# Low part of the hidden state by a scan, and another order of products, sigmoids and waits in a recurrent loop

## The diff under test

The state's two parts become separate tensors with three elements to each of its values, of which the middle one is the value. `pace` holds tanh, o's sigmoid and 0; `h_hi` holds 0, the high part and -16. A scan computes state = a * state - b over three elements of each value: tanh * 16 (from the -16 and 0 before it, or from the scan's initial value), times o's sigmoid, less the high part, and that is the low part. There is one such scan for each half, with a count for each. The matmuls of f and g are put in another order, so that those of the first half of the outputs (m = 0) are finished after 16 matmuls and not after 20. ScalarE takes the tanh of the first half before o's sigmoid and that of the second half after it. On PE the wait for h stands before the wait for `gf_seeded`, and on VectorE the wait for `gf_ready` before that for `u_kept`. The whole h for the history is now formed after the low part.

```diff
@@ -20,8 +20,8 @@
 GATE_SCALE = W_SCALE * H_SCALE
 FAR = 1e30
 HIGH, LOW = 0, 1
-PARTS = ((HIGH, HIGH), (HIGH, LOW), (LOW, HIGH))
 NODE = 5
+TRIO = 3
 
 
 def build(nc, x, xt, condt, w_mod, w_gu, w_down, wk, wr, router, router_b, w1, b1, w2, b2, out):
@@ -118,11 +118,12 @@
         xp_o = sb("xp_o", [P, STEPS, W])
 
 
-        h16 = sb("h16", [P, 2, 2, KD, B], F16)
+
+        pace = sb("pace", [P, KD, B, TRIO])
+        h_hi = sb("h_hi", [P, 2, KD, B, TRIO], F16)
+        h_lo = sb("h_lo", [P, 2, KD, B, TRIO], F16)
         fold = sb("fold", [P, W, NODE, 2])
         cells = sb("cells", [P, W, NODE])
-        so = sb("so", [P, KD, B])
-        tc = sb("tc", [P, KD, B])
         hist = sb("hist", [P, 2, KD, P])
 
 
@@ -329,29 +330,35 @@
                 col = s % RING * BLOCK
                 st = c * STEPS + s
 
-                def pair(bk, lane, g, w, piece, m, k):
+                def product(bk, lane, g, w, part, m, k):
                     sums = gates[:, bk, col:col + BLOCK].rearrange("p (r q) -> p r q", q=LANE)
                     return pe.matmul(sums[:, :, lane * B:(lane + 1) * B],
                                      wr_h[:, w, k, g * D + m * P:g * D + (m + 1) * P],
-                                     h16[:, s % 2, piece, k].unsqueeze(1).to_broadcast([P, REP, B]),
+                                     part[:, s % 2, k, :, 1].unsqueeze(1).to_broadcast([P, REP, B]),
                                      start=False, stop=True, skip_group_check=True)
 
+                def gf(w, part, m, k):
+                    product(m, 0, 2, w, part, m, k)
+                    return product(m, 1, 0, w, part, m, k)
+
+                pe.wait_ge(hi_ready, KD * st + 1)
                 if s % SEED == 0:
                     pe.wait_ge(gf_seeded, c * (STEPS // SEED) + s // SEED + 1)
-
+                for m in range(KD):
+                    gf(HIGH, h_hi, m, 0)
+                    gf(LOW, h_hi, m, 0)
+                pe.wait_ge(hi_ready, KD * st + 2)
+                gf(HIGH, h_hi, 0, 1)
+                gf(LOW, h_hi, 0, 1)
                 for k in range(KD):
-                    pe.wait_ge(hi_ready, KD * st + k + 1)
-                    for m in range(KD):
-                        for w in (HIGH, LOW):
-                            pair(m, 0, 2, w, HIGH, m, k)
-                            pair(m, 1, 0, w, HIGH, m, k)
-
-                pe.wait_ge(lo_ready, st + 1)
-                for m in range(KD):
-                    for k in range(KD):
-                        pair(m, 0, 2, HIGH, LOW, m, k)
-                        mm = pair(m, 1, 0, HIGH, LOW, m, k)
-                    mm.then_inc(gf_done, 1)
+                    pe.wait_ge(lo_ready, KD * st + k + 1)
+                    mm = gf(HIGH, h_lo, 0, k)
+                mm.then_inc(gf_done, 1)
+                gf(HIGH, h_hi, 1, 1)
+                gf(LOW, h_hi, 1, 1)
+                for k in range(KD):
+                    mm = gf(HIGH, h_lo, 1, k)
+                mm.then_inc(gf_done, 1)
 
 
                 if st == 0:
@@ -360,10 +367,10 @@
                     pe.wait_ge(o_seeded, c * (STEPS // SEED) + s // SEED + 2)
                 elif s == STEPS - 1 and c + 1 < CH:
                     pe.wait_ge(o_seeded, (c + 1) * (STEPS // SEED) + 1)
-                for a, w in PARTS:
+                for w, part in ((HIGH, h_hi), (LOW, h_hi), (HIGH, h_lo)):
                     for m in range(KD):
                         for k in range(KD):
-                            mm = pair(2, m, 1, w, a, m, k)
+                            mm = product(2, m, 1, w, part, m, k)
                 mm.then_inc(o_done, 1)
 
             def route(m):
@@ -609,12 +616,13 @@
                     act.activation(fold[:, m * B:(m + 1) * B].rearrange("p b i q -> p b (i q)")[:, :, 4:7],
                                    gates[:, m, col:col + 3 * B].rearrange("p (q b) -> p b q", b=B), ACT.Sigmoid,
                                    scale=1.0 / GATE_SCALE).then_inc(gf_ready, 1)
+                act.wait_ge(c_ready, KD * st + 1)
+                act.activation(pace[:, 0, :, 0], cells[:, :B, NODE - 1], ACT.Tanh)
                 act.wait_ge(o_done, st + 1)
-                act.activation(so[:].rearrange("p k b -> p (k b)"), gates[:, 2, col:col + W], ACT.Sigmoid,
+                act.activation(pace[:, :, :, 1], gates[:, 2, col:col + W].rearrange("p (k b) -> p k b", b=B), ACT.Sigmoid,
                                scale=1.0 / GATE_SCALE).then_inc(o_ready, 1)
-                for m in range(KD):
-                    act.wait_ge(c_ready, KD * st + m + 1)
-                    act.activation(tc[:, m], cells[:, m * B:(m + 1) * B, NODE - 1], ACT.Tanh).then_inc(tc_ready, 1)
+                act.wait_ge(c_ready, KD * st + 2)
+                act.activation(pace[:, 1, :, 0], cells[:, B:, NODE - 1], ACT.Tanh).then_inc(tc_ready, 1)
 
             def keep_onehot(m):
                 act.wait_ge(oh_turned, m + 1)
@@ -814,12 +822,25 @@
                 v.tensor_copy(gates[:, 2, at:at + SEED * BLOCK].rearrange("p (a r) -> p a r", r=BLOCK)[:, :, :W],
                               xp_o[:, s:s + SEED]).then_inc(o_seeded, 1)
 
+            def high_part(at, k):
+                v.scalar_tensor_tensor(h_hi[:, at, k, :, 1], pace[:, k, :, 1], H_SCALE, pace[:, k, :, 0], ALU.mult,
+                                       ALU.mult).then_inc(hi_ready, 1)
+
+            def low_part(at, k):
+
+                def run(t):
+                    return t.rearrange("p b i -> p (b i)")[:, :W + 1]
+
+                v.tensor_tensor_scan(run(h_lo[:, at, k]), run(pace[:, k]), run(h_hi[:, at, k]), H_SCALE, ALU.mult,
+                                     ALU.subtract).then_inc(lo_ready, 1)
+
             def cell(c, s):
                 st = c * STEPS + s
                 ahead = s + SEED if s % SEED == 0 and s + SEED < STEPS else 0 if s == STEPS - 2 and c + 1 < CH else None
-                v.wait_ge(u_kept, st + 1)
                 for m in range(KD):
                     v.wait_ge(gf_ready, KD * st + m + 1)
+                    if m == 0:
+                        v.wait_ge(u_kept, st + 1)
                     half = fold[:, m * B:(m + 1) * B].rearrange("p b i q -> p (b i) q")
                     v.tensor_tensor_scan(cells[:, m * B:(m + 1) * B].rearrange("p b i -> p (b i)"), half[:, :, 0], half[:, :, 1],
                                          0.0, ALU.subtract, ALU.mult).then_inc(c_ready, 1)
@@ -827,17 +848,19 @@
                     if ahead == 0:
                         v.wait_ge(xp_ready, 3 * (c + 2))
                     seed_gf(ahead)
-                nxt = h16[:, (s + 1) % 2]
-                for m in range(KD):
-                    v.wait_ge(tc_ready, KD * st + m + 1)
-                    v.scalar_tensor_tensor(nxt[:, HIGH, m], so[:, m], H_SCALE, tc[:, m], ALU.mult, ALU.mult).then_inc(hi_ready, 1)
-                h = hist[:, c % 2, :, s::STEPS]
-                v.scalar_tensor_tensor(h, so[:], H_SCALE, tc[:], ALU.mult, ALU.mult).then_inc(h_ready, 1)
+                at = (s + 1) % 2
+
+                v.wait_ge(o_ready, st + 1)
+                high_part(at, 0)
+                v.wait_ge(tc_ready, st + 1)
+                high_part(at, 1)
+                for k in range(KD):
+                    v.wait_ge(hi_ready, KD * (st + 1) + k + 1)
+                    low_part(at, k)
+                v.scalar_tensor_tensor(hist[:, c % 2, :, s::STEPS], pace[:, :, :, 1], H_SCALE, pace[:, :, :, 0], ALU.mult,
+                                       ALU.mult).then_inc(h_ready, 1)
                 v.wait_ge(c_ready, KD * (st + 1))
                 v.tensor_copy(fold[:, :, 1, 0], cells[:, :, NODE - 2]).then_inc(u_kept, 1)
-                v.wait_ge(h_ready, st + 1)
-                v.wait_ge(hi_ready, KD * (st + 2))
-                v.tensor_tensor(nxt[:, LOW], h, nxt[:, HIGH], ALU.subtract).then_inc(lo_ready, 1)
                 if ahead is not None:
                     seed_o(ahead)
 
@@ -898,7 +921,11 @@
             clear = linked(v.memset(fold[:], 0.0))
             v.wait_ge(in_cond, 16)
             v.tensor_scalar(ys[:], cond_s[:], D ** -0.5, None, ALU.mult)
-            at = linked(v.tensor_scalar(h16[:, 0, HIGH], cond_s[:], H_SCALE, None, ALU.mult))
+            v.memset(pace[:, :, :, 2], 0.0)
+            v.memset(h_hi[:, :, :, :, 0], 0.0)
+            at = linked(v.memset(h_hi[:, :, :, :, 2], -H_SCALE))
+            v.wait_ge(chain, at)
+            at = linked(v.tensor_scalar(h_hi[:, 0, :, :, 1], cond_s[:], H_SCALE, None, ALU.mult))
             v.wait_ge(chain, at)
             modulate(0)
             at = linked(v.tensor_tensor(ys2[:], ys[:], ys[:], ALU.mult))
@@ -907,8 +934,10 @@
                           ys2[:].unsqueeze(3).to_broadcast([P, KD, B, STEPS])).then_inc(ys_ready, 1)
             v.wait_ge(in_mod, 16)
             v.tensor_tensor(wmod2[:], wmod_s[:], wmod_s[:], ALU.mult).then_inc(squared, 1)
-            v.scalar_tensor_tensor(h16[:, 0, LOW], cond_s[:], H_SCALE, h16[:, 0, HIGH], ALU.mult,
```

(5 more changed lines are left out.)

## The computation

```python
x_proj = jnp.einsum('bli,ig->blg', x, Wk)

def step(carry, xp_t):
    c, h = carry
    gates = xp_t + h @ Wr
    f, o, g = jnp.split(gates, 3, axis=-1)
    sf = jax.nn.sigmoid(f)
    c_new = c * sf + (1.0 - sf) * jnp.tanh(g)
    h_new = jax.nn.sigmoid(o) * jnp.tanh(c_new)
    return ((c_new, h_new), h_new)
```

## The kernel as it stood

| what | value |
|---|---|
| profiled execution, its own time | 1850.74 us |
| its span | 1848.7 us |
| PE, DVE, ACT busy | 1679.1, 1107.1, 836.5 us (91%, 60%, 45%) |
| chain that ended last, by engine | PE 74%; ACT 11%; DVE 11%; issue 4% |
| chain that ended last, by line | gates L334 58%; h L833 7%; so L613 6%; tc L617 5% |
| matmuls of the recurrence, L334 | x36864 (36 in each of 1024 steps) |
| expert matmuls, L390 | x496, x256 and x240 (four in each of 248 steps) |
| DVE, mean of one: scan L824, h L833, low part L840 | 171, 161, 162 ns |
| ACT, mean of one: sigmoid L613, tanh L617 | 173, 196 ns |
| PE, start of one step's products to the next, ordinary step | 1.65 us (1062.99 to 1064.64) |
| the same, to a step that begins with a wait for `gf_seeded` | 1.74 us (1064.64 to 1066.38) |
| the same, with four matmuls of L390 and one of L391 between | 1.70 us (1015.69 to 1017.39) |
| in the ordinary step, the first of the 36 to the next background matmul | 0.91 us (1062.99 to 1063.90) |

### One profiled run, no edit

The page is one execution under the profiler, slowest core; times in us unless marked ns, Lnnn a source line. Parts: engine busy times, 40 slices in busy tenths (PEclk is TensorE's granted clock), DMA queues, the critical chain, the costliest instruction groups (busy, mean ns, idle before and its releaser), DMA issues.

```text
span 1848.7 us, 96765 instructions
## 1 busy us (share of the span) xinstructions
PE 1679.1 (91%) x40057; PEld 1373.9 (74%) x40057; DVE 1107.1 (60%) x8425; ACT 836.5 (45%) x5624; POOL 11.5 (1%) x12
## 2 busy tenths in 40 slices
PE   2578799999999999999999999999999999999898
PEld 1467687777778777777777777777777778777776
DVE  8665565656656565665656566565656666565441
ACT  1244445454444545444444544444454444545342
POOL 2000000000000000000000000000000000000000
PEclk9876699999999999999999999999999999999688
DMA  4000000000000000000000000000000000000000
GB/s 188 7 4 9 3 3 9 4 12 4 12 3 4 12 4 12 3 12 3 4 12 3 12 3 12 4 4 12 4 12 4 12 3 4 9 6 4 6 4 7
DMA packets 9560, 20.76 MB, mean 11 GB/s; under 512 B 1536, under 2 KB 7712, under 8 KB 8864
## 3 DMA queue, kind: packets, MB, share of 16 engines
q1 hardware_dynamic: 9120, 14.58, 2.3%
HBM read 12.48 MB, written 2.10 MB: 8 GB/s over the span
## 4 chain that ended last, share of the span: by engine, by line
PE 74%; ACT 11%; DVE 11%; issue 4%; DMA 0%; SPq 0%; DVEq 0%
PE gates L334 58%; DVE h L833 7%; ACT so L613 6%; ACT tc L617 5%; PE mm_b L390 4%; PE mm_a L390 2%; PE turn_a L390 2%; PE mm_b L391 1%; PE mm_b L323 1%; PE turn_b L399 1%; PE mm_c L290 1%; PE mm_a L290 1%; PE mm_a L391 1%; PE turn_b L381 1%; PE mm_a L323 1%
## 5 line engine op out<-in xcount | busy, mean ns | idle before, releaser
L334 PEld LDWEIGHTS gates<-h,wr_h 128*128 128x128 f16 x36864 | 1001.3, 96 | 372.1 <-DVE h L833 251.8
L334 PE MATMUL gates<-h,wr_h 128*128 128x32 f16 x36864 | 1096.0, 177 | 112.8 <-DVE h L833 64.1
L609 ACT ACTIVATE fold<-gates 128x6 f32<-128x6 f32 x2048 | 285.0, 178 | 785.0 <-PE gates L334 785.0
L824 DVE TENSOR_TENSOR_SCAN cells<-fold 128x10 f32<-128x10 f32 x2048 | 265.2, 171 | 516.1 <-ACT fold L609 509.3
L833 DVE SCALAR_TENSOR_TENSOR h<-so,tc 128x2 f16<-128x2 f32 x2048 | 260.8, 161 | 167.8 <-ACT tc L617 147.4
L617 ACT ACTIVATE tc<-cells 128x2 f32<-128x2 f32 x2048 | 306.6, 196 | 3.0 <-DVE cells L824 3.0
L613 ACT ACTIVATE so<-gates 128x4 f32<-128x4 f32 x1024 | 177.2, 173 | 126.5
L399 PE MATMUL turn_b<-w_s,hid 128*128 128x256 f32 x512 | 175.7, 430 | 0.0
L840 DVE TENSOR_TENSOR h<-hist,h 128x4 f16<-128x4 f32 x1024 | 165.9, 162 | 3.3 <-issue 3.3
L837 DVE COPY fold<-cells 128x4 f32<-128x4 f32 x1024 | 166.9, 163 | 0.0
L835 DVE SCALAR_TENSOR_TENSOR hist<-so,tc 128x4 f32<-128x4 f32 x1024 | 161.9, 158 | 0.0
(11 more groups left out here) (144 smaller groups left out, 1003.5 us busy)
## 6 DMA issues: line engine op xcount, KB each, us to landing
w_s<-in_w SPq DMA_DIRECT2D x2, 2048.0 KB, 13.8
xt_s<-in_xt SPq DMA_DIRECT2D x16, 128.0 KB, 2.5
x_s<-in_x SPq DMA_DIRECT2D x16, 128.0 KB, 2.1
out<-y_s SPq DMA_DIRECT2D x16, 128.0 KB, 2.0
wq_s<-in_w_gu SPq DMA_DIRECT2D x3, 384.0 KB, 5.6
wr_s<-in_wr SPq DMA_DIRECT2D x1, 768.0 KB, 7.7
wk_s<-in_wk SPq DMA_DIRECT2D x1, 768.0 KB, 9.3
wq_s<-in_w_down SPq DMA_DIRECT2D x2, 352.0 KB, 8.1
```

What stands on the lines that cost most here:

```text
L334: return pe.matmul(sums[:, :, lane * B:(lane + 1) * B], wr_h[:, w, k, g * D + m * P:g * D + (m + 1) * P], h16[:, s % 2, piece, k].unsqueez ...
L609: act.activation(fold[:, m * B:(m + 1) * B].rearrange("p b i q -> p b (i q)")[:, :, 4:7], gates[:, m, col:col + 3 * B].rearrange("p (q b) ...
L824: v.tensor_tensor_scan(cells[:, m * B:(m + 1) * B].rearrange("p b i -> p (b i)"), half[:, :, 0], half[:, :, 1], 0.0, ALU.subtract, ALU.mul ...
```

## On the chip

The kernel now needs 0.78% more time.

The changed kernel takes 1865.49 us (median, 1864.96 to 1870.9) against 1852.38 us before: the ratio is 1.0078, with a 95% interval of 1.0059 to 1.0097. It is slower by about 13 us, or 0.8%.

The account below looks back on a forecast made before the run. Bound by 1024 recurrent steps looping through four engines; 23 to 78 us from 776 steps plus 0 to 20 us from seed steps, minus 10 to 20 us for DVE, likeliest 58 us net: 1795 us, range 1750 to 1838.

Parts of the forecast that it names:

- The terms of its own sum: Whole kernel: 776 steps gain 23 to 78 us, seed steps 0 to 20 us, minus 10 to 20 us for DVE.
- The step that failed: PE in each step: 36 matmuls at about 0.025 us each, 0.91 us, so the first fold starts 0.10 us earlier.
- The earlier first fold and tanh: Ordinary step: fold after 16 matmuls, not 20, at 0.60 us; tanh 1.09, h product 1.40; 0.03 us saved.
- The order of the two waits: Needed wait put first: up to 0.06 us more saved per step and 0.09 us in 256 seed steps.
- The expert steps: The 248 steps with expert matmuls take 1.70 us with PE nearly full, so they gain little.
- DVE's added work: One more small DVE operation per step; 0.62 us background operations run into the next scan; 10 to 20 us lost.
- The rival given: Low scans miss PE's thirteenth and fifteenth matmul; 0.15 us more in ordinary steps, about 1880 us; chance of slower 0.12.

## Review

### Why the prediction was wrong

The prediction expected a gain, 1795 us and at least 1750 and at most 1838. The kernel got 13 us slower, 1865.5 against 1852.4 us. (The terms of its own sum, 3 to 88 us gained, give 1765 to 1850 us and not that range; the measured time lies outside both.)

**The main cause.** The change lays the f16 values of h three elements apart, so that a scan can run over them. In half of the matmuls the two values that are streamed again and again then lie on either side of a 16-byte boundary. Such a matmul takes longer: in the same step those whose pair crosses start 32 ns apart and those whose pair does not 25 ns, and the 36 of a step take 1.02 to 1.04 us and not 0.91. With only this layout put into the kernel before, it took 1965.8 us (+113 us); with the changed kernel laid out in groups of four elements, no pair of which crosses, it took 1753.8 us (-112 us against the changed kernel). In the kernel before, neighbouring values put across a boundary took 2066.5 us, and a gap of three inside one block 1855.2 us. The boundary does it, not the gap. That the tensors themselves start on such boundaries was not read directly; all layouts measured here agree with it.

TensorE's clock is not the cause. It was granted at 0.50 (1.2 GHz) for 157 us in the kernel before, for 191 us in the changed one and for 338 us with the values across a boundary, and at 1.00 (2.4 GHz) else. In the steps that no such stretch touches, the mean step took 1.684 us before, 1.699 in the changed kernel, 1.883 across the boundary and 1.590 in groups of four.

**The step that failed.** The prediction priced the 36 matmuls of a step of the changed kernel "at about 0.025 us each" (0.91 us), from the kernel before, while the diff changed the operand that they stream from neighbouring to spaced elements. With 0.028 to 0.029 us each on average, o's last matmul starts 0.11 to 0.12 us later. It also said that ScalarE waits for o's last matmul, and did not ask what follows if that matmul moves: the first fold started 0.65 to 0.67 us into the step in place of the forecast 0.60, o's sigmoid at 1.23 in place of 1.19, the h product at 1.44 in place of at most 1.40.

**The earlier first fold and tanh** were forecast to save 0.03 us per step, or up to 0.10 with the waits. The mechanism was right and without the slower matmuls the larger figure held: ordinary steps went from 1.65 to 1.55 us in the changed kernel with four elements to a value. It took 1753.8 us, 98 us less than the kernel before, near the fast end of the predicted range. In the changed kernel as measured the first tanh came at 1.07 to 1.10 us, where it is 1.02 with four elements to a value, and o's sigmoid waited behind it for PE.

**The order of the two waits** was forecast at up to 0.06 us per step and 0.09 us in the steps that wait for the seed too. Exchanged alone in the kernel before, they gave 46 us (1806.7 us): the scan came 0.07 us closer to the fold, of which 0.03 us reached the end of an ordinary step, and steps with two waits went from 1.74 to 1.62 us. So this was a real gain, hidden in the result by a larger loss. In the changed kernel it shows as steps with two waits of 1.66 us. The new order of products and tanhs was not run alone; with four elements to a value it and the waits together bring 98 us, of which the waits alone give 46 in the kernel before.

**The expert steps** were forecast to gain little, since PE is nearly full there. They have no slack, so the slower matmuls count in full: most went from 1.70 to 1.81 us and those with two waits from 1.74 to 1.82, 25 us over all, while with four elements to a value they took 1.69 us. In ordinary steps the gain and the loss cancel (1.65 and 1.66, 4 us over all), and steps with two waits gain 16 us. That is where the 13 us lie.

**DVE's added work** was forecast to cost 10 to 20 us. In the changed kernel it did not reach the end of a step: the h products stay 1.66 us apart across the 0.62 us operations, though some scans there start 0.07 us after the fold's end and not 0.03, since o's sigmoid is later still. Timeline of DVE in the changed kernel:

```profile
1021.86 0.28 DVE L826 SCALAR_TENSOR_TENSOR h_hi<-pace 128x2 f16<-128x2 f32 x2 [0.16 <-ACT pace L622]
...
1022.40 0.62 DVE L749 TENSOR_TENSOR q_near<-q_xn,q_unit 128x448 f32<-128x448 f32 x1
...
1023.52 0.28 DVE L826 SCALAR_TENSOR_TENSOR h_hi<-pace 128x2 f16<-128x2 f32 x2 [0.16 <-ACT pace L622]
```

With the matmuls at the full pace this slack is gone, and the mechanism shows, though smaller than forecast. In the changed kernel with four elements to a value, the scan of such a step starts 0.10 us after the fold's end and not 0.03, and the h product comes at 1.39 us and not at 1.33:

```profile
957.18 0.47 PE L335 MATMUL gates<-h_hi,wr_h 128*128 128x32 f16 x12
...
957.52 0.62 DVE L742 SCALAR_TENSOR_TENSOR q_xn<-hh,q_inv 128x448 f32<-128x448 f32 x1
...
958.57 0.26 DVE L826 SCALAR_TENSOR_TENSOR h_hi<-pace 128x2 f16<-128x2 f32 x2 [0.20 <-ACT pace L622]
```

Where expert matmuls follow, it is hidden. In the others it comes to some 3 us over all (an estimate: 27 ordinary steps and 13 with two waits have a long operation and are 0.06 us longer in the mean).

**The rival given**, a time of about 1880 us because the scans that form h's low part land too late for the matmuls that read it, did not happen. In an ordinary step of the changed kernel both low scans had ended 0.26 us after the step's start (1071.47), and the first matmul that reads them started at 0.37:

```profile
1071.45 0.28 DVE L834 TENSOR_TENSOR_SCAN h_lo<-pace,h_hi 128x5 f16<-128x5 f32 x2
...
1071.84 0.26 PE L335 MATMUL gates<-h_lo,wr_h 128*128 128x32 f16 x4
```

In no step of the trace did the second low scan end later than 0.27 us. That the measured 1865 us lies near the rival's figure is chance: the kernel got slower by another way, for which the prediction had no term.

The Trainium skill bears on this in "Advanced Engine Details and Errata", section "SBUF Cachelines": accesses that stay in one 16-byte line run at full performance, and a different line at each access costs a penalty. The runs agree for TensorE's streamed operand, and give the price for 32 columns of f16: 0.006 to 0.007 us for most matmuls whose two values lie in two lines.

### What to carry to other kernels

When a diff moves an operand, price the instructions that read it anew, even where their count and shape stay; take the spacing between the starts of matmuls, since their modelled durations show only a part of it (176 to 192 ns, where the spacing went from 25 to 31). A small operand that is broadcast to many columns should lie within one 16-byte block: here padding the group from three elements to four gave 112 us. Of two waits before one instruction, try first the one that is satisfied last; the other order cost 0.07 to 0.09 us at each such place here, and in a loop of 1024 steps that adds up. A step that fills an engine has no slack: a dearer instruction counts in full there, while elsewhere it can hide a gain.

### What the runs showed of the hardware

- A matmul of 128 rows and 32 streamed f16 columns, of which only two values differ, started every 0.025 us with both values in one 16-byte block, whatever the gap between them (neighbours, or 4, 6 or 8 bytes apart: 1852 to 1855 us), and every 0.031 us with the values in two blocks (2066.5 us). This was at a granted clock of 1.00 (2.4 GHz).
- The order in which two waits stand before an instruction matters: in the kernel before, with the late one second, VectorE's scan started 0.10 us after the fold's end, and with the late one first 0.03 us after it. On PE the step's first matmul started 0.31 us after the h product's start and then 0.22 us. The two exchanges together took the kernel from 1852.4 to 1806.7 us. Why the order counts was not tried.
